# The gate's products with x taken from the split parts of x, in another PSUM bank

## The diff under test

The two float32 matmuls on `x_again` become four float32r matmuls on `xt_hi` and `xt_lo` of chunk n, run two steps earlier (`gate_of_x`, ahead of `out_proj`), into 16 columns of `ps_qk`'s bank: the high part of x times both parts of the centred weights side by side (16 columns), the low part times their high part (8 columns). VectorE adds the two halves into `lead_x` (`lead_of_x`, after `place_sums`, ahead of `new_state` and `decayed`). In `total`, one more VectorE operation adds them to the projected part into `logit`, and the search for the two best reads `logit` instead of PSUM. The loads of `x_again` go.

```diff
             def out_proj(m2):
                 pe.wait_ge(s["glo_done"], m2.n + 1)
                 need(pe, s["z_done"], m2.n)
-                need(pe, s["besti_done"], m2.n)
...
-                pe.wait_ge(again_in[m2.par], m2.uses() * 16 + 16)
+                o.then_inc(s["y_done"], 1)
+
+            def gate_of_x(m0):
+                if isinstance(m0.n, int) and m0.n == 0:
+                    pe.wait_ge(s["gate_dve"], 1)
+                pe.wait_ge(s["rotated"], 2 * m0.n + 2)
                 for k in range(KD):
-                    o = pe.matmul(ps_y[:, D:D + E], x_again[:, m2.par, k, :], gw_mid[:, k, :], start=False,
+                    pe.matmul(ps_qk[:, 64:64 + 2 * E], xt_hi[:, m0.c, k, :], gw_two[:, k, :], start=k == 0, stop=False,
+                              skip_group_check=True)
+                    o = pe.matmul(ps_qk[:, 64:64 + E], xt_lo[:, m0.c, k, :], gw_two[:, k, 0:E], start=False,
                                   stop=k == KD - 1, skip_group_check=True)
-                o.then_inc(s["y_done"], 1)
+                o.then_inc(s["gx_done"], 1)
...
                     pe.wait_ge(s["xlo_done"], m0.n + 1)
-                    need(pe, s["rotated"], 2 * m0.n)
+                    need(pe, s["gx_out"], m0.n)
...
                     counts(m3)
+                if m0.live and not (isinstance(m0.n, int) and m0.n == 0):
+                    gate_of_x(m0)
                 if m2.live:
                     out_proj(m2)
...
+            def lead_of_x(m):
+                dve.wait_ge(s["gx_done"], m.n + 1)
+                both = ps_qk[:, 64:64 + 2 * E].rearrange("p (j e) -> p e j", j=2)
+                dve.tensor_reduce(lead_x[:, m.c, :], both, AX, ALU.add).then_inc(s["gx_out"], 1)
...
                 need(dve, s["x1_done"], m.n - 1)
+                dve.tensor_tensor(logit[:, m.par, :], ps_y[:, D:D + E], lead_x[:, m.c, :], ALU.add)
                 dve.tensor_tensor(z[:, m.par, :], ps_y[:, 0:D], x_tok[:, m.c, :], ALU.add)\
...
-                dve.max(best[:, :], ps_y[:, D:D + E]).then_inc(s["best_done"], 1)
+                hold(dve, s["z_done"], m.n + 1, v["dve_held"])
+                dve.max(best[:, :], logit[:, m.par, :]).then_inc(s["best_done"], 1)
...
                     norm(m1)
+                if m0.live and not (isinstance(m0.n, int) and m0.n == 0):
+                    dve.wait_ge(s["gx_done"], m0.n + 1)
                 if m3.live:
                     place_sums(m3)
+                if m0.live and not (isinstance(m0.n, int) and m0.n == 0):
+                    lead_of_x(m0)
                 if m0.live and m0.c < NC - 1:
                     new_state(m0)
                 if m0.live:
                     decayed(m0)
```

More of the change, by code:

```diff
@@ L266, in attention @@
         xt_hi, xt_lo = (sb(f"xt_{x}", [P, NC, KD, P], F32R) for x in ("hi", "lo"))
-        x_again = sb("x_again", [P, 2, KD, P])
+        gw_two = sb("gw_two", [P, KD, 2 * E], F32R)
+        lead_x = sb("lead_x", [P, NC, E])
+        logit = sb("logit", [P, 2, E])
         x_tok = sb("x_tok", [P, NC, D])
@@ L317, in attention @@
         table, table_spread = ps_mix[:, 1024:1024 + P], ps_mix[:, 1536:1536 + P]
-        names = """sp_held iota_out iota_set cut_done mark_pool mark_dve last_id_set ids_turned
+        names = """gx_done gx_out iota_out iota_set cut_done mark_pool mark_dve last_id_set ids_turned
         const_in decay_in fades_in fade_set gw_in ids_set
@@ L337, in attention @@
         xk_in = [sem(f"xk_in{c}") for c in range(NC)]
-        again_in = [sem(f"again_in{c}") for c in range(2)]
         col = [slice(512 * j, 512 * j + 512) for j in range(3)]
@@ L353, in load_rows @@
                 sp.dma_start(x_tok[:, m.c, :], xk[bass.ds(m.n * P, P), :]).then_inc(xk_in[m.c], 16)
-            def load_again(m):
-                sp.dma_start(x_again[:, m.par], xT[:, :, bass.ds(m.n * P, P)]).then_inc(again_in[m.par], 16)
             def load_rope(c):
@@ L402, in step @@
                         load_rows(m)
[L403 to L407, removed]
                 if isinstance(b, int) and b == 1:
@@ L439, in split_x @@
                 act.wait_ge(xt_in[m.c], (m.b + 1) * 16)
-                need(act, s["g_done"], m.n - NC + 1)
+                need(act, s["gx_done"], m.n - NC + 1)
                 act.activation(xt_hi[:, m.c], xt_raw[:, m.c], ACT.Copy).then_inc(s["xhi_done"], 1)
@@ L588, in out_proj @@
                 for k in range(VD // P):
-                    three(ps_y[:, 0:D + E], gt_hi[:, k, :], gt_lo[:, k, :], wp_hi[:, k, :], wp_lo[:, k, :],
-                          False, k == 0)
-                pe.wait_ge(again_in[m2.par], m2.uses() * 16 + 16)
+                    o = three(ps_y[:, 0:D + E], gt_hi[:, k, :], gt_lo[:, k, :], wp_hi[:, k, :], wp_lo[:, k, :],
+                              k == VD // P - 1, k == 0)
+                o.then_inc(s["y_done"], 1)
[3 more added lines that the diff above has]
+                pe.wait_ge(s["rotated"], 2 * m0.n + 2)
                 for k in range(KD):
-                    o = pe.matmul(ps_y[:, D:D + E], x_again[:, m2.par, k, :], gw_mid[:, k, :], start=False,
+                    pe.matmul(ps_qk[:, 64:64 + 2 * E], xt_hi[:, m0.c, k, :], gw_two[:, k, :], start=k == 0, stop=False,
+                              skip_group_check=True)
+                    o = pe.matmul(ps_qk[:, 64:64 + E], xt_lo[:, m0.c, k, :], gw_two[:, k, 0:E], start=False,
                                   stop=k == KD - 1, skip_group_check=True)
-                o.then_inc(s["y_done"], 1)
+                o.then_inc(s["gx_done"], 1)
             def turn_gated(m1):
@@ L685, in step @@
                 if isinstance(m0.n, int) and m0.n == 0:
-                    pe.wait_ge(s["gate_dve"], 1)
+                    gate_of_x(m0)
                     turn_proj(0)
@@ L702, in end @@
                 pe.wait_ge(s["count_done"], a.n)
+                pe.wait_ge(s["gx_out"], TILES)
                 pe.matmul(ps_iota, ones_b[:, :], before_b[:, :], start=True, stop=True).then_inc(s["iota_out"], 1)
@@ L815, in setup @@
                     dve.wait_ge(s["gate_pe"], 1)
-                    dve.tensor_tensor(gw_mid[:, :, :], gw[:, :, :], ps_y[:, 480:480 + E].unsqueeze(1).to_broadcast([P, KD, E]),
-                                      ALU.subtract).then_inc(s["gate_dve"], 1)
+                    chain(dve.tensor_tensor(gw_mid[:, :, :], gw[:, :, :],
+                                            ps_y[:, 480:480 + E].unsqueeze(1).to_broadcast([P, KD, E]), ALU.subtract))
+                    chain(dve.tensor_copy(gw_two[:, :, 0:E], gw_mid[:, :, :]))
+                    dve.tensor_tensor(gw_two[:, :, E:2 * E], gw_mid[:, :, :], gw_two[:, :, 0:E].bitcast(F32), ALU.subtract)\
+                       .then_inc(s["gate_dve"], 1)
                 if n == 1:
@@ L898, in best_two @@
             def best_two(m):
-                dve.max(best[:, :], ps_y[:, D:D + E]).then_inc(s["best_done"], 1)
+                hold(dve, s["z_done"], m.n + 1, v["dve_held"])
+                dve.max(best[:, :], logit[:, m.par, :]).then_inc(s["best_done"], 1)
             def best_at(m):
                 hold(dve, s["best_done"], m.n + 1, v["dve_held"])
-                dve.max_index(besti[:, :], best[:, :], ps_y[:, D:D + E]).then_inc(s["besti_done"], 1)
+                dve.max_index(besti[:, :], best[:, :], logit[:, m.par, :]).then_inc(s["besti_done"], 1)
             def chosen(m):
```

## The computation

```
y = retention(x)                      # q, k, v, a SiLU gate, a group norm, a projection
x1 = layernorm(x + y)                 # 4096 tokens x 256
logits = x1 @ gate_w.T                # 8 experts
two best experts of each token, 1024 slots for each expert
out = layernorm(x1 + sum of the two experts' relu MLPs, weighted)
```

## Baseline

| | |
|---|---|
| time, median of 3 runs | 788.55 us (785.15 to 788.65) |
| profiled execution, own time / span | 785.02 us / 783.2 us |
| TensorE matmul busy | 735.4 us, 94% |
| VectorE busy | 534.1 us, 68% |
| GpSimd busy | 481.0 us, 61% |
| ScalarE busy | 348.2 us, 44% |
| 100 to 300 us, TensorE / VectorE / GpSimd busy | 200.0 / 160.8 / 159.8 us |
| `x_again` loads | 32, of 128 KB each |

### One profiled run, no edit

One profiled execution on the slowest core, in us unless ns is written; L12 is line 12 of the kernel. 1 busy time (PEld: TensorE's weight loads), 2 busy tenths in 40 slices (PEclk: granted clock), 3 DMA queues, 4 the chain that ended last, 5 costly groups with the idle time before them and its releaser, 6 DMA issues.

```text
span 783.2 us, 16924 instructions
## 1 busy us (share of the span) xinstructions
PE 735.4 (94%) x5453; PEld 656.2 (84%) x5453; DVE 534.1 (68%) x1390; ACT 348.2 (44%) x723; POOL 481.0 (61%) x536
## 2 busy tenths in 40 slices
PE   4899999999999999997899999999999999999980
PEld 3788888888888888776689999999999999999970
DVE  7467787878878787888395665747556475664591
ACT  4435444344434444542154454435344353444582
POOL 4458877787878777767465444355443365544765
PEclk9999999999999999999999999999999999999995
DMA  7314432222212222412315242353523335222872
GB/s 236 117 49 103 100 88 58 68 67 65 69 54 60 55 67 61 130 56 74 133 57 162 38 144 42 54 156 55 141 41 116 78 54 161 37 40 42 230 246 79
DMA packets 56307, 72.10 MB, mean 92 GB/s; under 512 B 7870, under 2 KB 47550, under 8 KB 54336
## 3 DMA queue, kind: packets, MB, share of 16 engines
q1 hardware_dynamic: 41792, 53.60, 21.9%
q0 software_dynamic: 14464, 17.87, 13.0%
HBM read 49.24 MB, written 22.22 MB: 91 GB/s over the span
## 4 chain that ended last, share of the span: by engine, by line
PE 83%; ACT 3%; DVE 3%; issue 3%; POOL 3%; SPq 2%; DMA 2%; POOLq 0%; ACTq 0%; DVEq 0%
PE ps_h L1390 7%; PE ps_out L1390 7%; PE ps_out L1392 7%; PE ps_out L1391 7%; PE ps_h L1391 7%; PE ps_h L1392 7%; PE ps_o L566 6%; PE ps_mix L542 3%; PE ps_mix L544 3%; PE ps_mix L543 3%; PE ps_mix L682 3%; PE ps_o L572 2%; PE ps_t L599 2%; PE ps_y L542 2%; PE ps_y L544 2%
## 5 line engine op out<-in xcount | busy, mean ns | idle before, releaser
L1653 POOL DMA_INDIRECT acc_rows<-rows_out,acc_at_u x56 | 91.5, 1635 | 142.0 <-ACT rows_out L1355 129.2
L1328 ACT ACTIVATE hidden<-ps_h,b_all 128x512 f32<-128x512 f32 x128 | 87.3, 685 | 133.0 <-PE ps_h L1392 111.4
L1392 PE MATMUL ps_out<-w_hi,h_lo 128*128 128x256 f32 x512 | 144.2, 282 | 0.0
L1391 PE MATMUL ps_out<-w_lo,h_hi 128*128 128x256 f32 x512 | 144.2, 282 | 0.0
L1390 PE MATMUL ps_out<-w_hi,h_hi 128*128 128x256 f32 x512 | 144.0, 281 | 0.0
L1499 DVE CAST h_hi<-hidden 128x512 fp32r<-128x512 f32 x112 | 50.1, 448 | 112.2 <-ACT hidden L1328 111.7
L1390 PE MATMUL ps_h<-xg_hi,w_hi 128*128 128x512 f32 (+1 forms) x260 | 103.6, 399 | 0.4 <-ACT hidden L1328 0.4
L1501 DVE TENSOR_TENSOR h_lo<-hidden,h_hi 128x512 fp32r<-128x512 f32 x128 | 89.4, 698 | 20.5 <-ACT hidden L1328 16.7
L1390 PEld LDWEIGHTS ps_out<-w_hi,h_hi 128*128 128x128 f32 x512 | 97.0, 189 | 5.8 <-DVE h_lo L1501 0.4
L1391 PE MATMUL ps_h<-xg_lo,w_hi 128*128 128x512 f32 (+1 forms) x260 | 101.7, 391 | 0.0
L1391 PEld LDWEIGHTS ps_out<-w_lo,h_hi 128*128 128x128 f32 x512 | 96.8, 189 | 5.2
(11 more groups left out here) (216 smaller groups left out, 1722.2 us busy)
## 6 DMA issues: line engine op xcount, KB each, us to landing
landing<-in_w1T SPq DMA_DIRECT2D x7, 1024.0 KB, 4.7
landing<-in_w SPq DMA_DIRECT2D x7, 1024.0 KB, 6.9
xt_raw<-in_xT SPq DMA_DIRECT2D x32, 128.0 KB, 5.0
x_tok<-in_xk SPq DMA_DIRECT2D x32, 128.0 KB, 2.2
x_again<-in_xT SPq DMA_DIRECT2D x32, 128.0 KB, 4.6
x_rows<-x SPq DMA_DIRECT2D x32, 128.0 KB
acc_rows<-x SPq DMA_DIRECT2D x32, 128.0 KB, 1.8
acc_all<-acc_rows SPq DMA_DIRECT2D x8, 512.0 KB, 9.3
```

What stands on the lines that cost most here:

```text
L1328: act.activation(hidden[:, k % 2, :], ps_h[k % 2][:, :], ACT.Relu, bias=bias).then_inc(s["relu_done"], 1)
L1391: pe.matmul(out_, a_hi, b_lo, start=False, stop=False, skip_group_check=True)
L1392: return pe.matmul(out_, a_lo, b_hi, start=False, stop=last, skip_group_check=True)
L1653: pool.indirect_dma_start(acc_rows, bass.IndirectOffsetOnAxis(ap=acc_at_u[:, par, m:m + 1], axis=0), rows_out[:, par, m, :], None, compute ...
```

## Forecast, written ahead of the run

It took TensorE, busy throughout the retention stage, and an almost equally long ring through VectorE as the bound. Losing 0.25 us a sequence, 2 us over eight, plus 0.5 us in the drain gave 791.0 us; range 785.5 to 795.5 us.

## Timing with the edit

Slower: a run takes 0.59% more time than it did.

| | before | after |
|---|---|---|
| time, median | 788.21 us (785.15 to 789.24, 7 runs) | 792.52 us (789.51 to 794.77, 7 runs) |
| profiled execution, own time / span | 785.02 / 783.2 us | 793.52 / 791.7 us |
| bytes moved by DMA | 72.10 MB | 67.91 MB |

The ratio of the times is 1.0059, 95% interval 1.0036 to 1.0082: the kernel got slower by 4.3 us by the medians, although it moves 4.2 MB less.

A forecast was written before the change was run, and what follows sets the result against it.

The forecast's parts named there:

- three classes: Whole kernel's time against before: faster by over 0.5% chance 0.12, within 0.5% 0.6, slower by over 0.5% 0.28.
- three reasons: Retention stage: TensorE about 0.1 us less per chunk; VectorE's two operations lengthen its steps; drain adds about 0.5 us.
- 0 to 0.14 us less per chunk: TensorE, retention stage: two float32 matmuls (0.54 us) go, four passes of 0.10 to 0.135 us come; about 0.1 us less.
- a ring without slack: Retention stage: product waits for VectorE's probs, product's norm precedes the next probs; almost as long as TensorE's step, no slack.
- the tight step: The one of four retention steps where product's weight load idles 0.20 us after probs; should lose about 0.35 us.
- The drain: End of the retention stage, where VectorE's queue leads: the two new operations add about 0.5 us.

## Review

### Why the prediction had the direction, and where its reasons failed

The forecast was 791.0 us, 0.3% slower, in a range up to 795.5 us; measured were 792.52 us and 0.59% [0.36, 0.82]. The direction and the range held, though the likeliest of its three classes, within 0.5%, was just missed by the medians. Two of its three reasons did not hold: it expected 2 us from VectorE in the steady chunks, where VectorE cost nothing, and a small gain from TensorE, which lost some 2.7 us. That the sum came near is luck.

**The main cause is the place of the gate's matmuls in TensorE's order.** The change moved them from behind the output projection to ahead of it. At the old place four narrow passes lengthened the step by 0.35 us, at the new one by 0.45 us; that is 0.10 us in each of 32 chunks, on the engine that sets the step. With the call moved back behind the projection, the 26 chunks from the first write of `z` to the 27th (the steady stretch) took 273.16 us instead of 275.70 us (273.07 us before the change), and the kernel 0.25% more than before instead of 0.59%. With only the old matmuls moved ahead in the kernel before, the stretch took 276.06 us and the kernel 0.37% more. The move thus accounts for 0.34% of the 0.59%, some 2.7 us.

**The step that failed: "0 to 0.14 us less per chunk" on TensorE.** The prediction took 0.54 us, the busy time of a row that merges four weight loads, as what would go, and four new passes at 0.10 to 0.135 each as what would come. The new passes were priced well: 0.11 us each. The removed ones were not: their starts show that 0.57 us lay between the last wide pass and the state update, and 0.21 us still lie there without a gate, so only 0.36 us went. What was forecast as a gain of 0.1 us per chunk was a loss of 0.1 us. The form was not to blame: with plain float32 at the new place the kernel took 792.41 us, the same.

Why the place matters, as far as rows show it. The gate's narrow passes follow each other at 0.11 us, float32 and float32r alike. Behind a 264-column pass the second narrow pass starts 0.03 us after the first; behind a 16-column one it starts 0.11 us after. That reads as a weight load that runs under a wide pass and has nothing to hide under behind a narrow one. Ahead of the projection the gate follows the narrow counts, and all four of its passes are paid at 0.11 us. The Trainium skill ("TensorE: Matmul & The Clock Gate", section "LDWEIGHTS (loading the stationary operand)") puts a weight load at its columns divided by 1.2, in ns: 107 ns for 128 columns, as an estimate by that page. The trace agrees in the spacing of 0.11 us, but its load rows show 0.19 us for each of the gate's loads, and they overlap. The two counts are narrow too, in bf16 with load rows of 0.10 us, and start only 0.03 us apart. That the load is what spaces the gate's passes is thus a reading of these rows; no run changed the load alone.

**The second step that failed: two operations at 0.2 us each in a ring without slack.** The prediction saw the weight load of `product` (the matmuls that wait for VectorE's `probs`) stand 0.20 us in one chunk of four, read it as no slack, and charged 0.25 us per sequence of four chunks to the two new VectorE operations; how its 0.35 us for the tight step comes out of 0.2 us each is not worked out. The idle load held up no matmul: before and after the change, `product` starts 0.23 or 0.24 us behind the projection's last pass in every chunk between 100 and 300 us, as the projection's own passes do. And the operations were cheaper than taken. The one ahead of `probs` fits into a gap of VectorE's queue: in the three chunks of four that update the state, 0.18 us pass from `count` to `state_c` with it and without it; in the fourth, VectorE waits there for TensorE anyway. The one behind `probs` moves `z` by 0.08 us. With both left out, the steady stretch took 275.82 us instead of 275.70 us: they cost nothing there. They are close to costing something: with the gate moved back behind the projection, the stretch took 273.16 us with them and 272.73 us without, one profiled execution each.

What the prediction said of the ring itself, that it is almost as long as TensorE's work, is borne out. With the four matmuls left out and the operations kept, the steps of a sequence were 10.16, 10.55, 9.90 and 10.90 us, against 10.05, 10.58, 10.41 and 10.90 us before the change. The sum is 0.4 us shorter, and only the third step is clearly shorter, the one in which the prediction saw VectorE stand 0.31 us for TensorE.

**The drain held.** "About 0.5 us" was forecast for the end of the stage, where VectorE's queue leads; the last interval between two writes of `z` grew from 7.31 to 7.70 us. In all, VectorE's operations cost 0.17% to 0.20%, 1.3 to 1.6 us: 0.59% against 0.42% without them, 0.25% against 0.05% where the gate stood behind the projection. The intervals of either pair overlap, so these are estimates. Where the gate stood behind the projection, 0.43 us of it lie in the steady stretch and 0.42 us in the last five chunks (48.76 against 48.34 us). The rest, about 1 us with the gate ahead and 0.7 us with it behind, is not settled: the profiled executions differ ahead of the first `z`, where the granted clock differs too (0.83 to 1.00 from 20 to 40 us). With both costs taken out the kernel took 1.0005 times the time before [0.9987, 1.0022].

The loads of `x_again` were not waited for, as forecast: their 4.2 MB went and nothing came back.

### What to carry to other kernels

On a TensorE that sets the step, price a group of small matmuls by the starts around it, with and without it, not by the busy time of its rows: when it goes, the gap that it leaves does not close in full. Try narrow passes behind wide ones rather than behind other narrow ones: here the place was worth 0.10 us a chunk. A weight load that stands idle is not yet a matmul that starts late: look at the start of the matmul behind it, and take TensorE's work away in one run to see where the step stops.

### What the runs showed of the hardware

- Two float32 matmuls of 8 columns and four float32r matmuls of 16 and 8 columns took the same 0.44 us at the same place.
- From a 264-column pass to the state update's first matmul on 32-column weights 0.21 us pass, where the next 264-column pass follows after 0.12 us.
- A VectorE operation of 8 elements per partition shows 0.16 us and moves the next start by 0.08 us; the other one, in a gap of 0.18 us, moved nothing.
- A weight load that stood 0.17 to 0.24 us idle did not delay its matmul, 0.23 or 0.24 us behind a 512-column pass as without the idle time; one that stood 0.27 us delayed it by 0.03 us.
